# A new order of product blocks, layers and packing in a recommendation tower

## The diff under test

The operations and their operands stay; entries of the three lists change places. Tile 1's last block and a unit's transposes come ahead of tile 0's pair transposes. Both last blocks of tile 2 come ahead of tile 1's layers 2 and 3, and layer 1 of tile 2 comes ahead of tile 3's first block. Tile 2's layer 2 goes behind tile 3's last block, and its layer 3 behind the last tile's dense products. ScalarE and VectorE pack tiles 2 and 3 ahead of the second layers of tiles 1 and 2.

```diff
--- before.py
+++ after.py
@@ -496,17 +496,17 @@
             unit_evacuate(13)
             h1_first_half(1)
             unit_evacuate(14)
+            pack_tile(2)
             h2_first_half(1)
             unit_evacuate(15)
-            pack_tile(2)
             unit_evacuate(16)
+            h1_first_half(2)
             unit_evacuate(17)
-            h1_first_half(2)
             unit_evacuate(18)
-            h2_first_half(2)
             unit_evacuate(19)
             unit_evacuate(20)
             pack_tile(3)
+            h2_first_half(2)
             h1_first_half(3)
             h2_first_half(3)
 
@@ -706,16 +706,16 @@
             y_evacuate(0)
             zt_evacuate(1)
             h1_second_half(1)
-            h2_second_half(1)
             turn(2)
             pack_diagonals(2)
+            h2_second_half(1)
             y_evacuate(1)
             zt_evacuate(2)
             h1_second_half(2)
+            turn(3)
+            pack_diagonals(3)
             h2_second_half(2)
             y_evacuate(2)
-            turn(3)
-            pack_diagonals(3)
             zt_evacuate(3)
             h1_second_half(3)
             h2_second_half(3)
@@ -935,9 +935,9 @@
             gram_products(1, 2)
             unit_transpose(9)
             last_lookup(1, 1, 6, 8)
-            zt_transpose(0)
             gram_products(1, 3)
             unit_transpose(10)
+            zt_transpose(0)
             layer1_first_half(0)
             layer1_second_half(0)
             unit_transpose(11)
@@ -950,27 +950,27 @@
             unit_transpose(13)
             layer1_first_half(1)
             layer1_second_half(1)
+            unit_transpose(14)
             gram_products(2, 2)
-            unit_transpose(14)
+            gram_products(2, 3)
             layer2(1)
-            gram_products(2, 3)
             layer3(1)
             unit_transpose(15)
+            zt_transpose(2)
             unit_transpose(16)
-            gram_products(3, 0)
-            zt_transpose(2)
-            unit_transpose(17)
             layer1_first_half(2)
             layer1_second_half(2)
+            gram_products(3, 0)
+            unit_transpose(17)
             gram_products(3, 1)
             unit_transpose(18)
-            layer2(2)
             gram_products(3, 2)
-            layer3(2)
             unit_transpose(19)
             unit_transpose(20)
             gram_products(3, 3)
+            layer2(2)
             last_layer1_dense(range(M1))
+            layer3(2)
             zt_transpose(3)
             last_layer1_pairs()
             layer2(3)
```

## What the kernel has to compute

```python
e = jnp.stack([tbl_0[ids[:, 0]], ..., tbl_25[ids[:, 25]]], axis=1)
combined = jnp.concatenate([r_dense_features[:, None, :], e], axis=1)
interactions = jnp.einsum('bfd,bgd->bfg', combined, combined)
iu, ju = jnp.triu_indices(27, k=1)
z = jnp.concatenate([r_dense_features, interactions[:, iu, ju]], axis=1)
h = jnp.concatenate([z, r_dense_features], axis=1)
h = jnp.maximum(h @ W_top1 + b_top1, 0.0)      # 607 -> 512
h = jnp.maximum(h @ W_top2 + b_top2, 0.0)      # 512 -> 256
y = h @ W_top3                                 # 256 -> 1
```

## The kernel as it stood

| | before |
|---|---|
| time, median of 3 runs | 114.37 us (113.12 to 114.78) |
| profiled execution, its own time | 113.21 us |
| its span, first to last instruction | 111.4 us |
| TensorE matmuls busy | 98.9 us (89%) |
| GpSimd busy | 69.2 us (62%) |
| VectorE busy | 61.0 us (55%) |
| ScalarE busy | 52.7 us (47%) |
| granted TensorE clock, mean | 1.000 |

### Profiler output for the unedited kernel

How to read it: one execution, slowest core, us unless ns; L and a number is a source line. 1 busy time by engine, 2 the same in 40 slices (tenths; PEclk the granted TensorE clock), 3 DMA queues, 4 the chain that set the end, 5 groups by cost and what they waited for, 6 DMA issues and landing times.

```text
span 111.4 us, 3634 instructions
## 1 busy us (share of the span) xinstructions
PE 98.9 (89%) x1573; PEld 84.8 (76%) x1573; DVE 61.0 (55%) x122; ACT 52.7 (47%) x98; POOL 69.2 (62%) x71
## 2 busy tenths in 40 slices
PE   3999869987999999599999975999999779977892
PEld 3687448856888889499989964997898579956790
DVE  5896999869999997389005005622211720225222
ACT  6457638439939959916801244262123332223120
POOL 6889877787777787777777777677777600000000
PEclk9999999999999999999999999999999999999999
DMA  1999999677788999412212222112212100000000
GB/s 26 228 317 294 344 372 363 227 208 233 241 257 271 285 227 249 120 38 59 57 49 53 52 69 56 47 53 59 63 49 53 52 25 0 6 0 6 0 0 1
DMA packets 8224, 14.22 MB, mean 128 GB/s; under 512 B 2050, under 2 KB 4590, under 8 KB 8209
## 3 DMA queue, kind: packets, MB, share of 16 engines
q1 hardware_dynamic: 6289, 10.07, 30.1%
q0 software_dynamic: 1920, 3.94, 12.5%
HBM read 14.00 MB, written 0.00 MB: 126 GB/s over the span
## 4 chain that ended last, share of the span: by engine, by line
PE 65%; POOL 17%; ACT 6%; issue 6%; DVE 4%; POOLq 0%; ACTq 0%; DVEq 0%
POOL rows L263 16%; PE ps L800 11%; PE ps L824 10%; PE ps L752 7%; PE ps L874 6%; PE ps L769 6%; PE ps L791 6%; PE ps L749 6%; PE ps L773 5%; PE ps L817 2%; PE ps L812 2%; ACT hi L349 2%; PE ps L881 2%; DVE lo L520 1%; ACT feat L388 1%
## 5 line engine op out<-in xcount | busy, mean ns | idle before, releaser
L263 POOL DMA_INDIRECT rows<-in_gather_tables,index x60 | 67.5, 1124 | 18.4 <-issue 17.4
L749 PE MATMUL ps<-onehot,hi 128*128 128x512 f32 (+2 forms) x60 | 25.0, 417 | 1.3 <-DVE onehot L538 1.3
L752 PE MATMUL ps<-onehot,lo 128*128 128x512 f32 (+2 forms) x60 | 24.5, 408 | 1.1 <-DVE lo L520 1.1
L409 ACT ACTIVATE feat<-ps 128x384 f32<-128x384 f32 (+2 forms) x17 | 8.5, 506 | 28.6 <-PE ps L791 28.6
L538 DVE TENSOR_SCALAR onehot<-ids_rep,row_no 128x1024 fp32r<-128x1024 int32 (+2 forms) x31 | 19.4, 675 | 1.4 <-POOLq L268 1.1
L769 PE MATMUL ps<-onehot,hi 128*128 128x256 f32 (+1 forms) x64 | 16.8, 298 | 1.3 <-ACT onehot L384 1.3
L773 PE MATMUL ps<-onehot,lo 128*128 128x256 f32 (+1 forms) x64 | 15.7, 282 | 0.0
L800 PE MATMUL ps<-feat 128*32 128x26 f32 x1024 | 13.3, 194 | 2.7 <-ACT feat L409 2.0
L800 PEld LDWEIGHTS ps<-feat 128*32 128x32 f32 x1024 | 11.1, 110 | 5.4 <-ACT feat L409 2.5
L752 PEld LDWEIGHTS ps<-onehot,lo 128*128 128x128 f32 (+2 forms) x60 | 11.7, 195 | 4.6 <-DVE lo L520 2.4
L520 DVE TENSOR_TENSOR lo<-raw,hi 128x1024 fp32r<-128x1024 f32 (+3 forms) x15 | 14.2, 966 | 1.8 <-POOLq L268 1.1
(11 more groups left out here) (53 smaller groups left out, 93.4 us busy)
## 6 DMA issues: line engine op xcount, KB each, us to landing
raw<-in_tbl SPq DMA_DIRECT2D x8, 448.0 KB
ids_rep<-in_ids_oh SPq DMA_DIRECT2D x4, 512.0 KB, 5.9
rows<-in_gather_tables,index POOLq DMA_INDIRECT x60, 3.4
w_pairs_sb<-in_w_pairs SPq DMA_DIRECT2D x1, 702.0 KB
raw<-in_tbl SPq DMA_DIRECT2D x2, 320.0 KB, 5.5
raw<-in_tbl SPq DMA_DIRECT2D x2, 256.0 KB
w_dense_sb<-in_w_dense SPq DMA_DIRECT2D x1, 512.0 KB
w_sb<-in_w SPq DMA_DIRECT2D x1, 512.0 KB, 9.9
```

The source lines that it names most:

```text
L263: pool.indirect_dma_start(out=rows[:, u % ROW_BUFS, m, :], out_offset=None, in_=gather_tables, in_offset=bass.IndirectOffsetOnAxis(ap=inde ...
L749: nc.tensor.matmul(ps_lookup[g][:, j], hi[0:k, RING_AT[i] + c], matrix, start=(c == 0), stop=False)
L752: last = nc.tensor.matmul(ps_lookup[g][:, j], lo[0:k, RING_AT[i] + c], matrix, start=False, stop=(c == CHUNKS[i] - 1))
```

## Forecast, written ahead of the run

TensorE was taken as the bound from 60 us to the end, its work unchanged. Pauses closed and opened, 0.9 + 1.25 + 0.85 - 1.15, made 1.85 us less: 112.4 us, between 111.0 and 113.7.

## Timing with the edit

Change in run time: -0.69%.

The changed kernel takes 112.16 us (median of 20 runs, 111.77 to 113.05) against 113.11 us (median of 20 runs, 112.67 to 114.78). The ratio is 0.9931, with a 95% interval from 0.9907 to 0.9954: 0.8 us less. It is taken over fast runs alone, without three slow ones of the kernel before (114.37 us and above), so its 0.8 us differs from the 0.95 us between the two medians. Other times of one kernel spread over about 1 us. The profiled execution of the changed kernel took 112.74 us itself, 0.6 us above its median, while that of before (113.21) was near its own; so the two traces show less than the whole gain.

The account below looks back on a forecast made before the run.

Parts of the forecast that it names:

- Tile 0's pairs: Tile 0's pair transposes: 1.24 us wait for ScalarE filled, about 0.3 us back for the uncovered copy; gain 0.9 us.
- Tile 2's blocks ahead of tile 1's layers: Block (2, 3) earlier, packing under tile 1's layer 2: wait at tile 3's first block goes; gain 1.25 us.
- The closed wait: Tile 3's first block waits for a unit behind ScalarE's packing of tile 2: 1.46 us by row, 1.7 in full.
- what opens: Layer 3 of tile 1 follows layer 2 at once and waits some 0.45 us for VectorE.
- Direct waits at (3, 1) and (3, 2): Both blocks directly behind transposes of units they need: 0.57 us each, as at (3, 3); 1.15 lost together.
- Layers 2 and 3 of tile 2 moved to the end: Last block 2.2 us earlier, but pair transposes 3.1 us behind it against 1.74; 0.67 us wait filled, gain 0.85.
- The gathers off the path: Gathers end well ahead of the last units and stay off the path; no time charged.

Follow-up runs that it names:

- middle part alone: Kernel before with only tile 2's last blocks, layer 1 and packing moved as in the change; 112.93 us against 113.09, ratio 0.9961.

## Looking back

### Why the prediction had the direction and the range, and twice the gain

The forecast was 112.4 us, in a range from 111.0 to 113.7; its sum of 1.85 us less starts from the 114.37 measured then. The kernel takes 112.16. By the ratio that is 0.8 us less than the kernel before, for which more runs gave 113.11. That the level was met so closely is luck: two errors cancel, a starting point 1.3 us too high and a gain twice too large. From 113.11 the same sum would have given 111.3, 0.9 us below the measured time.

- **The main cause of the measured outcome** is that the change closes waits of TensorE and opens others nearly as large. Tile 0's part alone (product block (1, 3) and a unit's transposes ahead of the pair transposes) brings the whole gain: with only that, the kernel took 0.9912 of the time before, against 0.9931 for the full change. The rest closes a wait worth 1.5 us ahead of tile 3's first block and pays it back: the blocks (3, 1) and (3, 2) now stand behind the transposes of their own units and wait 0.61 us each. With these two waits covered by drawing the transposes one block ahead, and nothing else changed, the ratio fell to 0.9853. In that kernel's trace TensorE reached tile 3's last block 1.5 us sooner after layer 1 of tile 2, and then stood 0.83 us inside that block.
- **Tile 0's pairs, forecast 0.9 us less.** The mechanism was right, the size somewhat off in the trace. The wait of 1.24 us closed; but layer 1, now directly behind the pair transposes, waits for the first part of VectorE's copy and again for the second (six products took 1.04 us), and 0.6 us stay locally. The timed gain of this part alone is 1.0 us (interval 0.6 to 1.3), which holds both sizes.
- **Tile 2's blocks ahead of tile 1's layers, forecast 1.25 us less, with 0.57 charged at (3, 1).** Right in kind, too large. The wait ahead of tile 3's first block went. From the end of tile 1's layer 1 to the point where all pieces up to the block (3, 1) are done (before, the end of tile 2's layer 1; with the change, the end of unit 17's transposes), the trace went from 12.01 to 11.12 us, 0.9 less and not 1.25. Two terms were mis-sized. The closed wait was put at 1.7 us, as long as the weight loads stood idle; the matmuls stood 1.46, and with a block that then ran 0.07 faster it was worth 1.5. And what opens was put at 0.45, a wait of layer 3. From the end of layer 1 to the end of layer 3 of tile 1, with the transposes of unit 14, it took 4.37 us before (83.20 to 87.57) and 5.03 with the change (82.77 to 87.80), 0.66 more. The wait of layer 3 was even smaller than forecast (0.28 by its row); the time went into the two blocks in a row, whose 128 products took 1.92 us, and 1.80 to 1.90 in the four other kernels with this order, where the blocks (3, 1) and (3, 2) in a row took 1.45 (before, the block (2, 2) alone had already taken 1.00 instead of 0.75). Why TensorE is slower there was not settled. With this middle part alone the kernel took 0.9961 of the time before (0.4 us, interval 0 to 0.9), against the 0.7 us of the forecast's terms; its trace has 0.28.
- **Direct waits at (3, 1) and (3, 2), forecast 0.57 us each.** Right: 0.61 each, and a block that starts behind a wait takes 0.75 us in the chain where one without takes 0.68.
- **Layers 2 and 3 of tile 2 moved to the end, forecast 0.85 us less before the wait at (3, 2), 0.3 less with it.** This step failed. From unit 18's transposes to tile 3's pair transposes the trace has 6.63 us with the move and 6.42 without: it costs 0.2. The idle time that the move was to fill was 0.67 us and what was put there takes 2.5, so everything hung on small sizes: 3.4 us behind the last block and not 3.1, and blocks that take longer behind a wait. Timed, the kernel with these layers put back took 0.9904 of the time before; the full change took 0.9931; that difference is within the noise, its sign in the traces is not the forecast's.
- **The gathers off the path:** right; no transposes of a unit waited for its rows in the last 40 us.

By the traces, tile 0's part alone gives 0.73 us, the middle part alone 0.28, and the move to the end costs 0.2; that makes 0.8, as the timed runs of the full change have it, but its profiled execution showed 0.48. What made up the 0.3 between was not settled; the short pauses inside product blocks, some 0.2 us each and at other places in other executions, are of that size.

### What to carry to other kernels

When an in-order engine is the bound, price a reordering by both lists: what each moved piece now waits for, and what its old neighbours were covering with it. A wait closed by taking a piece away from somewhere often opens there: here the 0.6 us between a transpose, its evacuation and the product that needs it had been covered by layers that moved, and one block of distance in the list covered it again. A piece of over 2 us put into a gap of 0.7 us on the last stretch gained nothing here by itself. And for the length of a wait on TensorE take the matmuls' row: that of the weight loads, which run ahead, was 0.24 us longer at the same place.

### What the runs showed of the hardware that had not been expected

**Pauses inside the product blocks.** A block has 64 small matmuls and 64 weight loads and lasts about 0.7 us, where the 32 instructions of a layer 2 take 1.8, so TensorE runs through its instructions faster there than elsewhere. In some blocks it stands still for 0.1 to 1 us and the trace names no engine that it waits for. One such pause, near 65 us, is in every trace; these are the timelines of the kernel before and then of the changed one:

```profile
65.60 0.31 PE L800 MATMUL ps<-feat 128*32 128x26 f32 x11 [0.66 <-issue]
```

```profile
65.59 0.31 PE L800 MATMUL ps<-feat 128*32 128x26 f32 x11 [0.55 <-issue]
```

The other one lies in the last block. Its length followed how early TensorE got there: reached 29.1 us after the last lookup (both waits covered) it was 1.04 us between two weight loads, reached 31.1 us after it (the changed kernel) it was 0.1 us, and in the kernels that came there at 31.2 us or later it was absent. The page of the changed kernel shows a queue of instructions, for the whole kernel and all engines:

```profile
q8 instruction: 12, 0.20, 0.7%
```

That is 0.20 MB in 12 packets, 16 KB each. Their times fit the pauses. Ahead of the pause near 65 us one packet moves, and TensorE goes on 1.4 to 1.5 us after its end in all seven traces, though the pause itself is 0.5 to 0.9 us long (before: packet from 62.93 to 64.25, on at 65.60; changed kernel: 63.18 to 64.11, on at 65.59). The pause in the last block keeps the same distance: with both waits covered the packet ends at 95.93 and TensorE goes on at 97.34; in the changed kernel it ends at 97.12 and TensorE goes on at 98.61. With the waits covered and layers 2 and 3 of tile 2 at their old places it ends at 95.79, and TensorE came to the place only at 98.51, with no pause. So the likely cause is instructions that have not arrived yet, and a reordering that packs such blocks closer gives back part of its gain. It is inferred from these times; no run changed the supply itself. The slower stretch in the blocks (2, 2) and (2, 3) has no packet at that distance and is not explained by it.

The Trainium skill, in "Runtime: NRT & Kernel Launch", section "Instruction fetch mechanics", says that instructions are refilled in blocks of 16 KiB and that crossing into a new block is mostly hidden. The packet size agrees. If the pauses are such crossings, the 0.66 and 0.83 us above are not hidden.

**Seams between small and large products.** The 16 matmuls of layer 2 take 1.79 us in the chain when they follow a unit's transposes and 1.98 to 2.00 when they follow a product block. At the end that 0.2 us was paid. In tile 1 it was nearly traded: the transposes of unit 14, now behind layer 1 and no longer behind a product block, took 0.33 us in the chain instead of 0.48.
